# Expert-tile loop: earlier tile loads, stores on two queues, weight splitting and gate scaling on other engines

### Which function is being tuned?

```
h = edge(x)                                    # 8 images of 256x256: 2048 tokens of 256
h = h + attention_block(layernorm(h))          # 16 heads, window 125, FFN 1024, gelu
xf = layernorm(h)
probs = softmax(xf @ gate_w.T)                 # 16 experts
top_w, top_idx = top_k(probs, 4); top_w = top_w / sum(top_w)
act = silu(xf w1[e]) * (xf w3[e])              # hidden 128, each expert e
moe = sum over the 4 experts of top_w * (act w2[e])
shared = (silu(xf sw1) * (xf sw3)) sw2
result = h + moe + shared
```

### Which lines change?

SP loads tiles up to five pairs ahead of the pair whose result it stores (there are still three load buffers). SP stores the first tile of each pair and Pool the second. Pool subtracts for the weights 0 to 4 and 12 to 16, VectorE for 5 to 11 (before: Pool 0 to 8 and 14 to 16, VectorE 9 to 13). Pool scales `w2` in place of VectorE, and ACT rounds `w1` and `w2` within the step of the last image but one. Six dense steps in place of seven come before the tile loop. The gathered rows have four buffers in place of six; ACT multiplies them by the gates, and VectorE adds two pairs at once, then the two sums. The table of tiles and the ranking are worked out earlier among the dense steps.

```diff
-EARLY_LOW, MID_LOW = 9, 14
+EARLY_LOW, MID_LOW = 5, 12
-BEFORE = 7
-GOT = 6
+BEFORE = 6
+GOT = 4
+LAG = 3
...
-            def store_tiles(p):
+            def store_tile(p):
                 sp.wait_ge(sem["y_ready"], p + 1)
-                for z in range(2):
-                    sp.dma_start(xs[bass.ds(row_of(2 * p + z), P), :], tile_y[:, p % YTS, z]).then_inc(y_stored[p % YTS], 16)
+                sp.dma_start(xs[bass.ds(row_of(2 * p), P), :], tile_y[:, p % YTS, 0]).then_inc(y_stored[p % YTS], 16)
...
-            for p in range(XTS):
+            for p in range(XTS + 2):
                 load_tiles(p)
             for p in range(DUOS):
-                if p + XTS < DUOS:
-                    load_tiles(p + XTS)
+                if p + XTS + 2 < DUOS:
+                    load_tiles(p + XTS + 2)
                 if p > 0:
-                    store_tiles(p - 1)
-            store_tiles(DUOS - 1)
+                    store_tile(p - 1)
+            store_tile(DUOS - 1)
...
+            pool.wait_ge(sem["ffn_loaded"], 32)
+            pool.tensor_tensor(w2[:], w2[:], ls2[:].unsqueeze(1).broadcast_to([P, FC, D]), ALU.mult
+                               ).then_inc(sem["ls2_applied"], 1)
...
+            for p in range(DUOS):
+                pool.wait_ge(sem["y_ready"], p + 1)
+                i = 2 * p + 1
+                row = pool.value_load(table[0:1, WORDS + i:WORDS + i + 1], min_val=0, max_val=SLOTS + (SPARE - 1) * P)
+                pool.dma_start(xs[bass.ds(row, P), :], tile_y[:, p % YTS, 1]).then_inc(odd_stored[p % YTS], 16)
...
             def tile_result(p):
                 act.wait_ge(sem["y_done"], p + 1)
-                w(act, y_stored[p % YTS], 32 * (p // YTS))
+                w(act, y_stored[p % YTS], 16 * (p // YTS))
+                w(act, odd_stored[p % YTS], 16 * (p // YTS))
...
+            def picks_scale(t):
+                act.wait_ge(sem["gates_ready"], 3 * (t // BT + 1))
+                act.wait_ge(got_in[t % GOT], 16 * TOPK * (t // GOT + 1))
+                for k in range(TOPK):
+                    act.activation(got[t % GOT][:, k], got[t % GOT][:, k], ACT.Identity, scale=gates[:, t, k:k + 1]
+                                   ).then_inc(sem["picks_scaled"], 1)
...
-            dve.wait_ge(sem["ffn_loaded"], 32)
-            dve.tensor_tensor(w2[:], w2[:], ls2[:].unsqueeze(1).broadcast_to([P, FC, D]), ALU.mult
-                              ).then_inc(sem["w2_scaled"], 1)
...
             def picks_add(t):
-                dve.wait_ge(got_in[t % GOT], 16 * TOPK * (t // GOT + 1))
-                h = Hb[:, t]
-                for k in range(TOPK):
-                    w(dve, sem["picks_added"], TOPK * t + k)
-                    dve.scalar_tensor_tensor(out=h, in0=got[k][:, t % GOT], scalar=gates[:, t, k:k + 1], in1=h,
-                                             op0=ALU.mult, op1=ALU.add).then_inc(sem["picks_added"], 1)
+                some = got[t % GOT]
+                dve.wait_ge(sem["picks_scaled"], TOPK * (t + 1))
+                dve.tensor_tensor(some[:, 0:2], some[:, 0:2], some[:, 2:4], ALU.add).then_inc(sem["pick_part"], 1)
+                dve.wait_ge(sem["pick_part"], 2 * t + 1)
+                dve.tensor_tensor(Hb[:, t], Hb[:, t], some[:, 0], ALU.add).then_inc(sem["pick_part"], 1)
+                dve.wait_ge(sem["pick_part"], 2 * t + 2)
+                dve.tensor_tensor(Hb[:, t], Hb[:, t], some[:, 1], ALU.add).then_inc(sem["picks_added"], 1)
```

More of the change, by code:

```diff
@@ L76 @@
 scores_done negmax_ready exp_done pT_done pT_copied pv_done recip_ready ao_ready
-wo_scaled wo_done x2_ready base_part base_ready bias_scaled
+wo_scaled wo_done x2_ready base_part base_ready ls2_applied
 stats2 mv2 vars2 root2 xhat2_ready x2T_done h2_ready h2T_ready h2T_low
-w1_high w1_low w2_scaled w2_high w2_low ffn1_done raw_saved gelu_done hidden_high hidden_low ffn2_done h3_ready stats3 mv3 vars3 root3 bias3 xf_ready
+w1_high w1_low w2_high w2_low ffn1_done raw_saved gelu_done hidden_high hidden_low ffn2_done h3_ready stats3 mv3 vars3 root3 bias3 xf_ready
 xfT_done xfT_copied xfT_low gate_high gate_low gateT_done gateT_copied gate_done gate_max gate_shift gate_exp top_ready keys_set keys_ready replaced picked
-sum_ready inv_ready combine_ready masked ranked slot_part counted slots_ready gate_part gates_ready scattered0 scattered1 scattered2
-tile_part tile_cut tile_turned table_ready
+sum_ready inv_ready combine_ready masked ranked slot_part counted slots_ready gates_ready scattered0 scattered1 scattered2
+tile_part tile_turned table_ready
 ffn_loaded staged0 staged1 staged2 staged3 staged4 w_high w_low w_mid w_late pattern_set ones16_set prefilled
@@ L85 @@
 xt_loaded0 xt_loaded1 xt_loaded2 turned x_high x_low h_done silu_done hid_ready hT_done hid_high hid_low y_done y_ready
-y_stored0 y_stored1 y_stored2 got0 got1 got2 got3 got4 got5 picks_added out_stored
+y_stored0 y_stored1 y_stored2 odd_stored0 odd_stored1 odd_stored2 got0 got1 got2 got3 picks_scaled pick_part picks_added out_stored
 """.split()
@@ L126, in build @@
             got = []
-            for k in range(TOPK):
-                got.append(sb(f"picked{k}", [P, GOT, D], until=picks))
-                sb(f"kept{k}", [P, BLK], until=picks)
+            for n in range(GOT):
+                got.append(sb(f"picked{n}", [P, TOPK, D], until=picks))
+                sb(f"kept{n}", [P, 2 * BLK], until=picks)
         XT = sb("XT", [P, KC, NIMG * T], F32R)
@@ L273, in build @@
         y_stored = tuple(sem[f"y_stored{n}"] for n in range(YTS))
+        odd_stored = tuple(sem[f"odd_stored{n}"] for n in range(YTS))
         got_in = tuple(sem[f"got{n}"] for n in range(GOT))
@@ L283, in build @@
         ranks = bank[7][:, P:P + (BT + 1) * EXPERTS].rearrange("p (k e) -> p k e", e=EXPERTS)
-        turned_tables = bank[6][0:1, 0:WORDS + TILE_MAX]
+        turned_tables = bank[7][0:1, 2 * P:2 * P + WORDS + TILE_MAX]
         X_bank, H_bank, Y_bank = bank[0:2], bank[2:4], bank[4:6]
@@ L404, in _ @@
                 sp.wait_ge(scattered[b], 16 * BT * TOPK)
-            for p in range(XTS):
+            for p in range(XTS + 2):
                 load_tiles(p)
             for p in range(DUOS):
-                if p + XTS < DUOS:
-                    load_tiles(p + XTS)
+                if p + XTS + 2 < DUOS:
+                    load_tiles(p + XTS + 2)
                 if p > 0:
-                    store_tiles(p - 1)
-            store_tiles(DUOS - 1)
+                    store_tile(p - 1)
+            store_tile(DUOS - 1)
             for t in range(RTILES):
-                sp.wait_ge(sem["picks_added"], TOPK * (t + 1))
+                sp.wait_ge(sem["picks_added"], t + 1)
                 sp.dma_start(ov[:, t], Hb[:, t]).then_inc(sem["out_stored"], 16)
@@ L501, in _ @@
             pool.wait_ge(sem["const_b"], 16 * len(later_constants))
-            pool.tensor_tensor(b2[:], b2[:], ls2[:], ALU.mult).then_inc(sem["bias_scaled"], 1)
-            pool.wait_ge(sem["bias_scaled"], 1)
+            pool.tensor_tensor(b2[:], b2[:], ls2[:], ALU.mult).then_inc(sem["ls2_applied"], 1)
+            pool.wait_ge(sem["ls2_applied"], 1)
             step(0, 0, True, False, True)
@@ L511, in _ @@
             pool.tensor_tensor(w1low[:], w1[:], w1high[:].bitcast(F32), ALU.subtract).then_inc(sem["w1_low"], 1)
+            pool.wait_ge(sem["ffn_loaded"], 32)
+            pool.tensor_tensor(w2[:], w2[:], ls2[:].unsqueeze(1).broadcast_to([P, FC, D]), ALU.mult
+                               ).then_inc(sem["ls2_applied"], 1)
             base_bias(NIMG - 2)
             base(NIMG - 2)
+            h2_low(NIMG - 2)
             pool.wait_ge(sem["w2_high"], 1)
             pool.tensor_tensor(w2low[:], w2[:], w2high[:].bitcast(F32), ALU.subtract).then_inc(sem["w2_low"], 1)
-            h2_low(NIMG - 2)
             base_bias(NIMG - 1)
@@ L555, in _ @@
                 weights_low(k, "w_late")
+            for p in range(DUOS):
[3 more added lines that the diff above has]
+                pool.dma_start(xs[bass.ds(row, P), :], tile_y[:, p % YTS, 1]).then_inc(odd_stored[p % YTS], 16)
             for n in range(YTS):
-                pool.wait_ge(y_stored[n], 32 * len(range(n, DUOS, YTS)))
+                pool.wait_ge(y_stored[n], 16 * len(range(n, DUOS, YTS)))
+                pool.wait_ge(odd_stored[n], 16 * len(range(n, DUOS, YTS)))
             for t in range(RTILES):
-                w(pool, sem["picks_added"], TOPK * (t - GOT + 1))
+                w(pool, sem["picks_added"], t - GOT + 1)
                 for k in range(TOPK):
                     pool.indirect_dma_start(
-                        out=got[k][:, t % GOT], out_offset=None, in_=xs,
+                        out=got[t % GOT][:, k], out_offset=None, in_=xs,
                         in_offset=bass.IndirectOffsetOnAxis(ap=index[:, t // BT, t % BT, k:k + 1], axis=0)
@@ L870, in turn_tables @@
             def turn_tables():
-                pe.wait_ge(sem["tile_cut"], 2)
+                pe.wait_ge(sem["tile_part"], 16)
```

(80 more changed lines are left out.)

### Where does the old version spend its time?

How to read it: one execution, slowest core, us unless ns; L and a number is a source line. 1 busy time by engine, 2 the same in 40 slices (tenths; PEclk the granted TensorE clock), 3 DMA queues, 4 the chain that set the end, 5 groups by cost and what they waited for, 6 DMA issues and landing times.

```text
span 840.3 us, 14005 instructions
## 1 busy us (share of the span) xinstructions
PE 672.8 (80%) x4347; PEld 492.1 (59%) x4347; DVE 491.8 (59%) x1144; ACT 330.2 (39%) x700; POOL 297.8 (35%) x247
## 2 busy tenths in 40 slices
PE   4589997989799798997698899496867767779882
PEld 1355555555465564655467688375766666668661
DVE  2346587685775858688555475338543333335886
ACT  1234334343243424344345676343333443443220
POOL 3443325134351333123416546747210000004774
PEclk9798999999899898999699999798899999999996
DMA  5143520704207050040002033223213333332443
GB/s 169 38 143 103 183 63 2 244 1 160 84 5 239 0 200 6 0 162 0 0 2 96 1 95 102 101 74 110 84 45 120 109 119 118 115 108 79 123 119 119
DMA packets 64827, 76.50 MB, mean 91 GB/s; under 512 B 6872, under 2 KB 58888, under 8 KB 64520
## 3 DMA queue, kind: packets, MB, share of 16 engines
q1 hardware_dynamic: 60168, 63.27, 23.8%
q0 software_dynamic: 4608, 12.59, 4.7%
HBM read 31.75 MB, written 44.04 MB: 90 GB/s over the span
## 4 chain that ended last, share of the span: by engine, by line
PE 42%; DVE 21%; issue 11%; POOL 8%; DMA 6%; SPq 6%; ACT 4%; DVEq 0%; POOLq 0%; ACTq 0%
PE bank L576 10%; PE bank L702 6%; POOL picked L562 6%; PE bank L585 5%; DMA xt<-xs 5%; PE bank L618 5%; SPq L390 3%; PE bank L673 3%; PE bank L682 3%; DVE root L1248 2%; PE bank L589 2%; DVE root L1251 2%; PE bank L639 2%; POOL xs L545 2%; SPq L395 2%
## 5 line engine op out<-in xcount | busy, mean ns | idle before, releaser
L1026 ACT ACTIVATE prob<-bank,negmax 128x128 f32<-128x128 f32 (+1 forms) x256 | 90.2, 424 | 99.6 <-DVE negmax L1335 95.7
L562 POOL DMA_INDIRECT picked<-xs,index x48 | 51.3, 1070 | 167.5 <-DMA xs<-tile_y 153.2
L1335 DVE TENSOR_REDUCE negmax<-bank 128x2 f32<-128x512 f32 (+1 forms) x96 | 64.8, 680 | 23.0 <-PE bank L673 21.7
L1341 DVE COPY pT<-bank 128x512 f32<-128x512 f32 x96 | 65.3, 681 | 18.4 <-PE bank L682 18.3
L682 PE MATMUL bank<-idf,prob 128*128 128x128 f32 x384 | 65.7, 296 | 9.5 <-ACT prob L1026 9.4
L585 PE MATMUL bank<-gray,band 128*128 128x512 f32 x96 | 47.0, 628 | 12.0 <-DVE band L1399 12.0
L545 POOL DMA_INDIRECT xs<-XR,index x48 | 48.2, 1005 | 23.1 <-issue 14.2
L682 PEld LDWEIGHTS bank<-idf,prob 128*128 128x128 f32 x384 | 42.6, 146 | 21.2 <-ACT prob L1026 10.6
L673 PE MATMUL bank<-QKT 64*128 64x128 f32 (+1 forms) x256 | 54.8, 315 | 0.0
L576 PE MATMUL bank<-XT,W 128*128 128x512 f32 x160 | 54.8, 404 | 0.0
L673 PEld LDWEIGHTS bank<-QKT 64*128 64x128 f32 x256 | 36.9, 193 | 30.3 <-issue 30.3
(11 more groups left out here) (192 smaller groups left out, 1700.5 us busy)
## 6 DMA issues: line engine op xcount, KB each, us to landing
xs<-pattern SPq DMA_DIRECT2D x6, 4224.0 KB, 14.7
xt<-xs SPq DMA_DIRECT2D x64, 128.0 KB, 2.0
xs<-tile_y SPq DMA_DIRECT2D x64, 128.0 KB, 1.7
staged<-in_expertsT SPq DMA_DIRECT2D x17, 384.0 KB, 4.1
xin<-in_x SPq DMA_DIRECT2D x24, 256.0 KB, 6.8
result<-Hb SPq DMA_DIRECT2D x16, 128.0 KB, 1.9
xs<-pattern SPq DMA_DIRECT2D x1, 1280.0 KB, 11.0
w<-in_w1T SPq DMA_DIRECT2D x1, 1024.0 KB, 4.9
```

Of the source, the lines that this page charges most:

```text
L562: pool.indirect_dma_start(out=got[k][:, t % GOT], out_offset=None, in_=xs, in_offset=bass.IndirectOffsetOnAxis(ap=index[:, t // BT, t % BT ...
L1026: a = act.activation(prob[:, n % 2, h * keys:h * keys + keys], S[k][:, h * keys:h * keys + keys], ACT.Exp, bias=negmax[:, u, n, h:h + 1])
L1335: dve.tensor_reduce(negmax[:, u, n, 0:heads], S[k][:].rearrange("p (h k) -> p h k", h=heads), AX.X, ALU.max, negate=True).then_inc(sem["ne ...
L1341: dve.tensor_copy(pT[:, n // 3 % 2, 4 * (n % 3):4 * (n % 3) + 4], TP[n % 2][:].rearrange("p (q k) -> p q k", q=4)).then_inc(sem["pT_copied ...
```

### How long did it take before?

| | before |
|---|---|
| median of 3 runs | 844.37 us (843.98 to 845.08) |
| profiled execution | 842.28 us, span 840.3 us |
| PE busy | 672.8 us (80%) |
| DVE busy | 491.8 us (59%) |
| ACT busy | 330.2 us (39%) |
| POOL busy | 297.8 us (35%) |
| chain that ended last | PE 42%, DVE 21%, issue 11%, POOL 8%, DMA 6%, SPq 6%, ACT 4% |

### What did the forecast say?

SP's DMA issue was taken to bound the tile loop, then TensorE after the change. 844 - 28 (loop) - 4 (scaling) - 4 (subtractions) - 3 (dense step) + 2 (ending) = 807 us, range 794 to 823.

### What happened to the run time?

The edit saved 8.6% of the run time.

The changed kernel takes 770.91 us (median of 4 runs, 769.79 to 773.19), the kernel before, beside it, 844.17 us (842.67 to 845.08): a ratio of 0.9137, 95% interval 0.9112 to 0.9162. Forecast were 807 us and 794 to 823, so the gain of 73 us is twice the 37 us that were summed.

What follows compares the result with a forecast made beforehand.

Steps and rivals of the forecast that it cites:

- Loop, forecast 28 us: Loop over 32 tile pairs: SP's DMAs set 4.47 us a pair; with three, TensorE bounds it at 3.6, saving 28 us.
- Scaling of w2, forecast 4 us: Ahead of the loop: the scaling of w2, 3.73 us, leaves VectorE's chain, counted as 4 us saved.
- Pool's subtractions, forecast 4 us and at most 7.3: Ahead of the scatters: four weight subtractions leave Pool, at most 7.3 us saved, of which 4 were counted.
- One dense step moved behind the loop, forecast 3 us: 24 matmuls, at least 3.3 us, move behind the loop under Pool's gathers; 3 us saved, tail length kept.
- Tail, forecast 2 us longer: After the last gather: four scalings on ACT, then three additions, cost perhaps 2 us more; four gather buffers should not stall.
- the two ways in which the change might have lost: Loop: Pool store exceeds 4.47 us, end about 855 us; or lower granted clock gives back some of 28 us.

### Why was the prediction wrong?

It named the right bound of the loop and the right direction. It missed the time because two terms ahead of the tile loop were sized by the busy time of the work that moved, not by the waits that this work held in a queue, and because nothing was counted for the new order among the dense steps. Against the sum of 37 us the trace gained 5.6 us more in the attention step, 8.9 in the FFN, 9.0 in the dense steps ahead of the loop, 3.5 in the tail and 2.9 in the loop; 3.6 more lie in the stretch ahead of all this, which varies by 5 us between runs, and are not counted to the change.

The main cause of the measured gain of 73 us is in two halves. In the tile loop SP had to issue two loads and two stores per pair of tiles, one pair in 4.47 us, and TensorE waited 34.8 us for tiles; with one store of each pair on Pool a pair takes SP 3.3 us, and the loop shrank from 148.84 to 117.91 us. With both stores put back on SP it took 140.22 us and SP's 4.46 us per pair came back. The other half is 34.6 us ahead of the loop. Of these, 9.6 fall in the last attention step and 12.9 in the FFN, where ACT and Pool no longer wait for another engine with ready work behind them in their queues; 12.0 fall among the dense steps.

- **Loop, forecast 28 us: right, measured 30.9.** It said that SP's four DMAs set the pace, that three would take 3.35 us a pair, and that TensorE would then go at 3.6. SP took 3.3; the loop went at 3.7 (117.91 / 32), its last stores included. Asking further ahead is the smaller part: with loads asked for two pairs less far ahead the loop took 124.95 us, 7 to 11 us longer than in the traces with the changed loop. "DMA Optimizations" on the Trainium skill's page "Perfetto Trace Analysis" says that balancing DMAs over the engines that can issue them may help where descriptor generation is the bottleneck. Dividing the stores over two engines helped here, by 24 us in the run with the stores put back; of the 1.1 us that a DMA costs SP, the DMA instruction itself is 0.36, so descriptor generation is not shown to be the limit.
- **Scaling of w2, forecast 4 us: the failed step.** It said that 3.73 us leave VectorE's chain. The chain did run through that instruction, but only since ACT stood at the rounding of w2 and waited 6.77 us for it, with the step's exponentials behind in its queue. With the scaling alone put back on VectorE the step took 39.14 us, as in runs that left the step alone (37.71 to 39.90). With ACT's two roundings put back ahead of the exponentials as well it took 47.38, as in the kernel before (47.37). So taking the roundings out of the way is worth 7.5 to 9.7 us, and moving the scaling alone about nothing. Of the 9.6 us between the two kernels 5.6 are TensorE's idle time, which held one wait of 8.05 us for the exponentials, and 4.0 its clock: 0.50 behind that wait, so that the step's 275 matmuls took 38.57 us, against 34.57 in the changed kernel and up to 37.0 in runs with one other part put back that had a slower stretch there too.
- **Pool's subtractions, forecast 4 us and at most 7.3: the second failed step.** Four subtractions take 7.25 us, but ahead of them Pool waited 15.6 us for ACT's rounding, and the scatters waited behind them although their index had been ready for 16.6 us. ACT in turn waited 12.0 us for these scatters, as it writes the third block's rows to the buffer that they read, and the last FFN block's gelus stood behind that in its queue. With weights 5 to 8 put back on Pool, Pool's wait of 15.6 us was there again, ACT's was 10.7 us, and the stages up to the loop took 10.0 us longer.
- **One dense step moved behind the loop, forecast 3 us: too small; the third failed step is the new order beside it, which the sum put at nothing.** With the dense step put back ahead, the way to the loop took 4.2 us longer. From the last gelu to the loop 12.0 us were gained in all. The other 8 us fall where the tile table, the gate work and VectorE's subtractions were put in another order among the dense steps; no run takes these apart, and that stays open.
- **Tail, forecast 2 us longer: wrong by 3.5, in sign too.** First gather to end went from 73.81 to 72.27 us. The new ending does cost more, as forecast: from the last gather's start to the end it takes 10.6 us in place of 9.1. But from the first gather to the last it takes 61.7 us in place of 64.7: Pool's gathers came out shorter, 1,010 ns in place of 1,070, 48 x 0.06 = 2.9 us. Why they did was not tried.

As for the two ways in which the change might have lost: a Pool store took Pool 0.54 us (its address load is not in that), far from the 4.47 us at which it would have become the pace, and the granted clock in the fuller loop was 0.98 from 582 to 692 us, so it gave nothing back.

### What carries over to other kernels?

A wait on the chain names an instruction; what its removal is worth is read from what stands behind it in the same engine's queue. Before an operation that has to wait on another engine, put the work that is ready and urgent; here that was exponentials that feed TensorE and scatters that free a buffer. When TensorE is what stands still, look at its granted clock behind the stop too: here up to 4.0 of 9.6 us were lost there. In a loop of small transfers, count the issues per turn on each queue. Here their sum was the loop's period, and giving one issue to an idle engine was worth 24 us, asking for data earlier 9.

### What did the runs show of the hardware?

VectorE and Pool can hold each other up. In the run with only the scaling put back on VectorE, a subtraction of weights on VectorE began 0.05 us behind Pool's:

```profile
562.18 5.39 POOL L538 TENSOR_TENSOR W<-staged,W 128x768 fp32r<-128x768 f32 x3
562.23 6.17 DVE L1602 TENSOR_TENSOR W<-staged,W 128x768 fp32r<-128x768 f32 x1
```

It ended 0.83 us behind the last of Pool's three, and TensorE waited 3.1 us for the table that VectorE writes next. In the changed kernel the same VectorE instruction took 0.95 us, from 557.16, and Pool's three began at 558.05, as it ended: in these two traces it matters which of the two starts first. The kernel before shows it both ways in one place. VectorE's scaling (399.82 to 403.54) began beside a Pool subtraction that ran until 401.39, and took 3.72 us; with the scaling put back on VectorE at a moment when Pool was idle, it took 2.28. So some 1.4 of the 3.73 us that the chain showed for it were a wait for Pool. And an addition on Pool that elsewhere takes 1.29 us took 3.31 beside the scaling:

```profile
401.35 3.31 POOL L456 TENSOR_TENSOR Hb<-Hb,b 128x512 f32<-128x512 f32 x1
```

The Trainium skill's page "SBUF — State Buffer", section "SBUF: two separate sides", says that a VectorE operation with two inputs in SBUF and a Pool operation that reads SBUF exclude each other, whoever starts first, for a whole instruction. The traces agree that the one that starts second waits; but in the first case VectorE waited for three Pool instructions in a row, not for one.
